# A four-class inverse transform, the bias in TensorE's sums and a new order of the batches, in a Hyena block with a mixture of experts

## The chip, the cores and the metric

The kernel runs on one NeuronCore of a Trainium2 chip (trn2). The metric is the time of one execution on the device, in microseconds (us), as the median of several runs. TensorE (PE in the profile, PEld for its weight loads), VectorE (DVE), ScalarE (ACT), GpSimd (POOL) and SyncE (SP) each run their own program in order, and wait for one another by counting semaphores.

## The reference

One layer on x of shape [8, 512, 256] in float32. First a Hyena block with a residual and a norm, then a mixture of experts with a residual and a norm:

```python
u = x @ W_in + b_in                                # 3 * 256 channels
uc = u[t-2] * w0 + u[t-1] * w1 + u[t] * w2 + b     # short convolution along t
x0, x1, v = split(uc); v = v * x1
k = gen_filter(...)                                # small network of sines
v = irfft(rfft(pad(v)) * conj(rfft(k)))[:, :512] + filter_bias
x = layernorm(x + (v * x0) @ W_out + b_out)        # per token, 256 values

probs = softmax(x @ gate_w.T); top_w, top_idx = top_k(probs, 4)     # 16 experts
moe = sum over the 4 of w2[e] @ (silu(w1[e] @ x) * (w3[e] @ x)) * top_w / sum(top_w)
shared = sw2 @ (silu(sw1 @ x) * (sw3 @ x))
out = layernorm(x + moe + shared)
```

## The kernel before

The work has two parts. The first goes batch by batch (8 batches of 512 tokens): Hyena block, norm, gate, shared expert, and the scattering of each token's row, four times, into a table in DRAM sorted by expert. The second takes 144 tiles of 128 rows from that table, runs each through its expert in split float32 (a high and a low half per operand, three products), scatters the results back and sums the parts per token, with the last norm.

In the batch part every engine runs `body(i, q, h)` for i = 0 to 8, in a software pipeline: in body(i) the transform of batch i, the input projection of batch i+1, the gate and shared expert of batch i-1, and the scatters of batches i-2 and i-1. Batch 0 has no gate work, batch 7 no next projection, and body(8) only finishes batch 7's routing. The order on each engine is written out by hand.

TensorE in body(i): `forward` (L774) of both halves of the frequencies (f = 0, 1) for even and odd samples (s = 0, 1) into four banks; the projection `project_u(i+1)` (L796), 36 matmuls with x in two halves xT_hi and xT_lo; the transposes of the normed x1 of batch i-1 (L924); the inverse transform (L887), which takes Y for two halves of the frequencies and two classes of output samples (even and odd) with 256 columns each; `gates` (L936) and `shared_in` (L944); the transposes of z(i+1) (L818); the output projection `project_out` (L828); `shared_out` (L953) and `ranks` (L968). A float32 matmul shows as two records.

VectorE in body(i): for f = 0 and 1, `fold_V` (L1383, L1384) makes the sum and difference of even and odd samples, L1458 to L1464 multiply by the filter's spectrum, and L1472 and L1473 make Y; then the short convolution of batch i+1 (`conv`, L1369), `make_z` (L1376), the gated output yx (L1493), `logits` (L1558, L1560), `top` (L1569 to L1582, the one-hot compare is L1576), `gated` (L1588), `residual` (L1631, L1387) with `norm_var` (L1394 to L1402, six small operations), `add_shared` (L1595), `norm_scales` (L1407, L1409), `slots` (L1603 to L1613, the last a cast to integers) and `end_rows` (L1642 to L1647).

POOL in body(i): scatters 8 to 12 of the 16 of batch i-2 (L715), `round_x(i+2)` (L624, a DMA that rounds x to its high half), `add_bias(i)` (L636, b_out added to the residual's x), its last 3 scatters, `add_tap` and `add_newest` (L643, L648, the last two terms of x0 of batch i+1), `rest_x(i+2)` (L630, the low half of x) and the first 8 scatters of batch i-1. In body(0) it also issues the loads of the experts' high halves (L662, L664). The rounding transfers and these loads share one DMA queue.

ScalarE evicts and rounds, makes the first taps, the norms and the exponentials, and fills the rows to be scattered (`fill_rows`, L1220). The tap of x0 that POOL adds (L1133) is written into `prod`, the tile of the spectral products, so it waits for Y and the products wait for POOL.

## Time and profile before

| | us |
|---|---|
| median of 3 runs | 582.78 (581.8 to 584.52) |
| the profiled execution | 583.77 |
| its span, first to last instruction | 581.9 |
| PE busy | 525.6 (90%) |
| DVE busy | 455.5 (78%) |
| ACT busy | 372.7 (64%) |
| POOL busy | 371.4 (64%) |
| mean granted TensorE clock | 0.957 of full speed |

### The profile page before, as it was taken

Reading aid. Unit: us, or ns where it says so; the run is one execution under the profiler, and the core shown is the slowest. Engines: PE = TensorE matmul, PEld = TensorE weight load, DVE = VectorE, ACT = ScalarE, POOL = GpSimd, SP = SyncE. Lnnn points to the kernel's source line nnn. Section 1 sums busy time; section 2 is a strip of 40 time slices with the busy share of each in tenths; the row PEclk is TensorE's granted clock in tenths of the full one; section 3 lists DMA queues with packets and bytes.
Section 4 is the critical chain, followed back from the end, with each engine's and each line's share of the span. In section 5 each row is a group of like instructions: output and inputs, shape, how many; then the busy total and the mean of one; then the engine's idle time right before and its main releaser. Section 6 shows DMA issues by size and latency. Waiting matters only on the chain. (4 is left out here: it accounts for less than half of the span.)

```text
span 581.9 us, 11116 instructions
## 1 busy us (share of the span) xinstructions
PE 525.6 (90%) x3164; PEld 460.1 (79%) x3165; DVE 455.5 (78%) x1063; ACT 372.7 (64%) x769; POOL 371.4 (64%) x337
## 2 busy tenths in 40 slices
PE   5999999999999999999778499999999998999655
PEld 2788888877878778787656399999999897998633
DVE  5878897989989899897869785555555887787854
ACT  4737576838668386584509166777777685876742
POOL 0172224787877878777676777777676675767730
PEclk9999999999999999999896799999999997999866
DMA  7639122562523324322983976666568998999975
GB/s 254 202 90 393 60 73 71 191 208 87 145 100 128 127 86 147 102 91 83 340 275 107 295 224 184 208 196 190 181 190 270 353 290 304 301 328 341 377 289 167
DMA packets 72375, 117.10 MB, mean 201 GB/s; under 512 B 10006, under 2 KB 54103, under 8 KB 72026
## 3 DMA queue, kind: packets, MB, share of 16 engines
q1 hardware_dynamic: 43114, 62.38, 34.4%
q0 software_dynamic: 21136, 45.76, 22.9%
q10 hardware_dynamic: 8080, 8.41, 4.1%
q8 instruction: 22, 0.36, 0.3%
q14 instruction: 23, 0.19, 0.1%
HBM read 72.87 MB, written 47.87 MB: 207 GB/s over the span
## 5 line engine op out<-in xcount | busy, mean ns | idle before, releaser
L743 POOL DMA_INDIRECT token_parts<-ty,goes x144 | 141.6, 983 | 59.8 <-issue 30.8
L715 POOL DMA_INDIRECT expert_rows<-row,slot x112 | 127.5, 1138 | 46.1 <-issue 31.2
L984 PE MATMUL bank<-w_hi,xtT_hi 128*128 x288 | 88.4, 307 | 8.6 <-DVE xtT_lo L1716 8.6
L985 PE MATMUL bank<-w_lo,xtT_hi 128*128 x288 | 81.8, 284 | 0.0
L986 PE MATMUL bank<-w_hi,xtT_lo 128*128 x288 | 81.6, 283 | 0.0
L774 PE MATMUL bank<-zt,mats 128*128 128x256 f32 x256 | 58.4, 383 | 5.1 <-DVE slot L1613 5.1
L984 PEld LDWEIGHTS bank<-w_hi,xtT_hi 128*128 128x128 f32 x288 | 55.4, 192 | 8.9 <-issue 8.8
L1254 ACT ACTIVATE ty<-bank,xt 128x256 f32<-128x256 f32 x144 | 60.4, 472 | 0.1
L887 PE MATMUL bank<-mats,Y 128*128 128x256 f32 x256 | 58.3, 387 | 1.7 <-DVE Y L1473 1.7
L774 PEld LDWEIGHTS bank<-zt,mats 128*128 128x128 f32 x256 | 47.8, 190 | 13.1 <-DVE slot L1613 7.1
L1716 DVE TENSOR_TENSOR xtT_lo<-bank,xtT_hi 128x512 fp32r<-128x512 f32 x72 | 49.3, 686 | 9.9 <-ACT xtT_hi L1243 9.8
L887 PEld LDWEIGHTS bank<-mats,Y 128*128 128x128 f32 x256 | 49.1, 194 | 8.8 <-issue 1.8
L985 PEld LDWEIGHTS bank<-w_lo,xtT_hi 128*128 128x128 f32 x288 | 55.7, 193 | 0.0
L986 PEld LDWEIGHTS bank<-w_hi,xtT_lo 128*128 128x128 f32 x288 | 55.6, 193 | 0.0
L1701 DVE TENSOR_TENSOR taT_lo<-bank,taT_hi 128x256 fp32r<-128x256 f32 x72 | 30.1, 419 | 30.1 <-ACT taT_hi L1230 29.0
L984 PE MATMUL bank<-w_hi,taT_hi 128*128 x144 | 47.5, 330 | 5.0 <-DVE taT_lo L1701 4.9
L1236 ACT ACTIVATE tsl<-bank 128x256 f32<-128x256 f32 x72 | 28.0, 389 | 36.3 <-PE bank L986 36.2
L1243 ACT CAST xtT_hi<-bank 128x512 fp32r<-128x512 f32 x72 | 42.5, 592 | 9.4 <-PE bank L1034 6.5
L1034 PE MATMUL bank<-ident,xt 128*128 128x128 f32 x288 | 44.2, 275 | 2.8 <-DMA xt<-expert_rows 2.7
L1121 ACT ACTIVATE up<-bank,chan 128x512 f32<-128x512 f32 x48 | 33.1, 689 | 19.8 <-PE bank L796 16.5
L986 PE MATMUL bank<-w_hi,taT_lo 128*128 x144 | 41.2, 286 | 0.0
L1709 DVE TENSOR_TENSOR ta<-bank,tsl 128x256 f32<-128x256 f32 x72 | 30.1, 418 | 13.9 <-ACT tsl L1236 13.9
(211 smaller groups left out, 1348.6 us busy)
## 6 DMA issues: line engine op xcount, KB each, us to landing
xt<-expert_rows SPq DMA_DIRECT2D x144, 129.0 KB, 3.3
row<-token_parts SPq DMA_DIRECT2D x21, 640.0 KB, 6.6
row_last<-token_parts SPq DMA_DIRECT2D x7, 640.0 KB, 6.5
xT<-in_xT SPq DMA_DIRECT2D x8, 512.0 KB, 4.5
xtok<-in_x SPq DMA_DIRECT2D x8, 512.0 KB, 3.4
w_hi<-in_w POOLq DMA_DIRECT2D x1, 4096.0 KB, 17.0
w_lo<-in_w SPq DMA_DIRECT2D x4, 1024.0 KB, 11.4
xT_hi<-in_xT POOLq DMA_DIRECT2D x7, 512.0 KB
```

What stands on the lines that cost most here:

```text
L715: pool.indirect_dma_start(out=rows_d, out_offset=bass.IndirectOffsetOnAxis(ap=slot[q][:, n:n + 1], axis=0), in_=src[:, n // TOPK, n % TOPK ...
L743: pool.indirect_dma_start(out=parts_d, out_offset=bass.IndirectOffsetOnAxis(ap=goes[:, q_ * UNROLL + u:q_ * UNROLL + u + 1].bitcast(U32), ...
L774: mm = te_.matmul(ps[:, part * D:(part + 1) * D], fwd[:, 2 * s + t, part * NF * P + f * P:part * NF * P + (f + 1) * P], src[:, 2 * s + t, ...
L887: mm = te_.matmul(bank[4 + c][:, s * 2 * P:(s + 1) * 2 * P], Y[:, f, s, part * D + c * P:part * D + (c + 1) * P], inv[:, part * NF + f, s ...
L984: te_.matmul(ps, x_hi, w_hi, start=first, stop=False)
L985: te_.matmul(ps, x_hi, w_lo, start=False, stop=False)
L986: return te_.matmul(ps, x_lo, w_hi, start=False, stop=last)
L1034: mm = te_.transpose(bank[j % 2][:, (a * DC + c) * P:(a * DC + c + 1) * P], xt[:, at, c * P:(c + 1) * P], ident[:, :])
L1121: sc.activation(up[n][:, 2:], bank[n % 2][:, :], ACT.Identity, bias=b_in[:, m:m + 1]).then_inc(act_u, 1)
L1243: sc.copy(xtT_hi[:, v % 2, :, :, :].rearrange("p a c t -> p (a c t)"), bank[v % 2][:, :]).then_inc(t_xhi, 1)
L1254: sc.activation(ty[:, u, :], bank[6 + v % 2][:, n * D:(n + 1) * D], ACT.Identity, scale=xt[:, q_ * UNROLL + u, D:D + 1]).then_inc(t_yc, 1)
L1716: ve.tensor_tensor(xtT_lo[:, v % 2, :, :, :].rearrange("p a c t -> p (a c t)"), bank[v % 2][:, :], xtT_hi[:, v % 2, :, :, :].rearrange("p ...
```

## The change

Inverse transform. The frequencies of the upper half are taken in mirrored order, so that Y of the two halves can be added and subtracted before the inverse. The output samples fall into four classes (sample number modulo 4) with 128 columns each, and each class needs one sum or difference of Y: 16 matmuls of 128 columns instead of 16 of 256. VectorE makes two more operations of 1024 elements for it. yx reads its bank in the new order of samples.

Bias. b_out is split into three bf16 parts on VectorE (`split_bias`, eight operations on 3 partitions in body(0)), and TensorE adds it with a matmul of three rows ahead of each pair in `project_out`. `add_bias` on POOL goes.

Norms. `norm_var` becomes four `bn_aggr` operations; ScalarE's square root adds the epsilon. The residual's statistics follow each half. The last norms change in the same way.

Order. TensorE takes the transposes of x1 after four of the six pieces of the projection, and the gates and the shared expert's first product ahead of the inverse, with the logits in bank 7; VectorE takes `logits` ahead of `make_z`. POOL takes `round_x` first, then all eight remaining scatters of batch i-2, then `rest_x`, then the adds of x0, with the last tap behind VectorE's rows, four scatters, the last add and four more scatters. ScalarE fills two of the four row blocks in the next body. The tap of x0 gets a tile of its own (`taps`). `slots` writes integers straight from its reduction, and `end_rows` drops one operation.

```diff
-GROUPS = (range(8), range(8, 13), range(13, TT * TOPK))
+GROUPS = (range(4), range(4, 8), range(8, TT * TOPK))
...
# POOL, body(i)
+                if two_next(i):
+                    round_x(i + 2)
                 if third:
                     pool.wait_ge(pe_x1T, DC * i)
-                    scatters(i - 2, q, groups_of(i - 2)[1])
...
+                    if has_this(i):
+                        pool.wait_ge(act_row, TT * (i - 1))
+                        scatters(i - 2, q, groups_of(i - 2)[2])
...
                 if has_next(i):
                     pool.wait_ge(dve_z, DC * (i + 2))
-                if not is0(i) and has_this(i):
-                    add_bias(i)
-                if third and has_this(i):
-                    scatters(i - 2, q, groups_of(i - 2)[2])
+                if two_next(i):
+                    rest_x(i + 2)
                 if has_next(i):
                     add_tap(i + 1, 1 - q, 0)
                     add_newest(i + 1, 1 - q, 0)
+                if is0(i):
                     add_tap(i + 1, 1 - q, 1)
-                    pool.wait_ge(ln_var, i + 1)
                     add_newest(i + 1, 1 - q, 1)
-                if two_next(i):
-                    if is0(i):
-                        pool.wait_ge(ln_nmr, 1)
-                    else:
-                        pool.wait_ge(dve_slot, SLOT_N * (i - 1) + 3)
-                    rest_x(i + 2)
-                if not is0(i):
+                else:
                     pool.wait_ge(dve_slot, SLOT_N * i)
-                    pool.wait_ge(dve_row, 3 * i)
-                    if not (isinstance(i, int) and i >= B - 1):
-                        pool.wait_ge(act_row, TT * i)
+                    pool.wait_ge(dve_row, ROW_N * i)
+                    if has_next(i):
+                        add_tap(i + 1, 1 - q, 1)
+                        pool.wait_ge(act_row, TT * i - 2)
                     pool.sem_inc(pool_seen, 1)
                     scatters(i - 1, 1 - q, groups_of(i - 1)[0])
+                    if has_next(i):
+                        add_newest(i + 1, 1 - q, 1)
+                        scatters(i - 1, 1 - q, groups_of(i - 1)[1])
...
# TensorE
                 for t in range(TT):
+                    te_.matmul(bank[4 + t // 2][:, (t % 2) * D:(t % 2 + 1) * D], ones_mask[0:TERMS, :], bias_rows[:, :],
+                               start=True, stop=False)
...
+            def inverse(i):
+                after(pe_e, dve_r, 2 * i)
+                for at, r in enumerate((3, 0, 1, 2)):
+                    if at < 2:
+                        pe_e.wait_ge(dve_Y, YN * (i + 1) - 1 + at)
+                    for c in range(DC):
+                        for part in range(2):
+                            kind = (part, 1, 1 - part, 0)[r]
+                            mm = te_.matmul(bank[4 + c][:, r * P:(r + 1) * P],
+                                            Y[:, kind, r % 2, part * D + c * P:part * D + (c + 1) * P],
+                                            inv[:, part, r * P:(r + 1) * P], start=(part == 0), stop=(part == 1))
+                        if at == QUAD - 1:
+                            mm.then_inc(pe_y, 1)
...
# VectorE
+            def split_bias():
+                steps = 0
+                for n in range(TERMS):
+                    whole = bias_rest[:, n - 1, :] if n else bout
+                    after(dve, bias_split, steps)
+                    ve.tensor_copy(bias_part[:, n, :], whole).then_inc(bias_split, 1)
+                    steps += 1
+                    if n < TERMS - 1:
+                        dve.wait_ge(bias_split, steps)
+                        ve.tensor_tensor(bias_rest[:, n, :], whole, bias_part[:, n, :], ALU.subtract).then_inc(bias_split, 1)
+                        steps += 1
+                dve.wait_ge(bias_split, steps)
+                ve.tensor_scalar(bias_rows[:, :], bias_part[:, 0, :], ident[0:TERMS, 0:1], None, ALU.mult).then_inc(bias_split, 1)
+                for n in range(1, TERMS):
+                    steps += 1
+                    dve.wait_ge(bias_split, steps)
+                    ve.scalar_tensor_tensor(bias_rows[:, :], bias_part[:, n, :], ident[0:TERMS, n:n + 1], bias_rows[:, :],
+                                            ALU.mult, ALU.add).then_inc(bias_split, 1)
...
+                if f:
+                    near, far = split(Y[:, 1, :, :]), prod[:, :, :, D:].rearrange("p h s d -> p s h d")
+                    dve.wait_ge(dve_Y, YN * i + 4)
+                    ve.tensor_tensor(split(Y[:, 0, :, :]), near, far, ALU.add).then_inc(dve_Y, 1)
+                    dve.wait_ge(dve_Y, YN * i + 5)
+                    ve.tensor_tensor(near, near, far, ALU.subtract).then_inc(dve_Y, 1)
...
                     for n in range(0, VC, 2):
                         conv(i + 1, n)
+                    if not is0(i):
+                        logits(i, 7)
                     make_z(i + 1)
+                if is0(i):
+                    split_bias()
...
+                for t in range(TT):
+                    dve.wait_ge(ln_bn, TT * n + t + 1)
+                    ve.bn_aggr(out=mv[:, t, :], in_=stats[:, t, :]).then_inc(ln_mv, 1)
```

## Rows read from the trace of the kernel before

**Rows 1.** Busy time by stretch: us, each engine (instructions), granted clock, DMA, GB/s.

```profile
59.50:93.90 34.40, 34.40 (x170) 28.57 (x168) 30.30 (x65) 20.58 (x32) 10.16 (x7) 1.00 0.14 47
...
236.90:272.80 35.90, 34.77 (x175) 28.66 (x172) 32.44 (x74) 24.17 (x36) 28.09 (x24) 1.00 0.25 88
```

**Rows 2.** Waits between 60 and 273 us: who for whom, total, times, longest.

```profile
PE bank L774 <- DVE slot L1613: 5.1, 5, 1.3
...
DVE r L1631 <- PE bank L828: 14.4, 13, 1.5
```

**Rows 3.** Timeline of TensorE in a steady batch: start, us, engine, line, operation, tiles.

```profile
110.70 7.07 PE L887 MATMUL bank<-mats,Y 128*128 128x256 f32 x32
117.61 1.85 PE L936 MATMUL bank<-gate,x1T 128*128 128x16 f32 x16
...
123.77 3.62 PE L828 MATMUL bank<-w_out,yx 128*128 128x256 f32 x16
...
129.13 0.67 PE L774 MATMUL bank<-zt,mats 128*128 128x256 f32 x2
```

**Rows 4.** Timeline of VectorE in the same batch and the start of the next.

```profile
100.37 0.69 DVE L1383 TENSOR_TENSOR V<-even,bank 128x512 f32<-128x512 f32 x1
...
107.76 1.23 DVE L1458 TENSOR_TENSOR prod<-V,spec 128x1024 f32<-128x1024 f32 x1
...
119.07 1.40 DVE L1493 SCALAR_TENSOR_TENSOR yx<-bank,chan,x 128x512 f32<-128x512 f32 x2
...
120.64 0.22 DVE L1560 TENSOR_TENSOR lg<-bank,lmax 128x64 f32<-128x64 f32 x1
...
122.63 0.81 DVE L1576 TENSOR_TENSOR onehot<-eidx,i 128x256 f32<-128x256 f32 x1
...
136.17 0.69 DVE L1383 TENSOR_TENSOR V<-even,bank 128x512 f32<-128x512 f32 x1
```

**Rows 5.** Groups by line and form: count, then busy us and mean ns of one.

```profile
L1607 DVE TENSOR_TENSOR onehot<-onehot,slot_e 128x256 f32<-128x256 f32 x8 | 3.3, 417 | 0.0
...
L1395 DVE TENSOR_TENSOR msum<-stats 128x4 f32<-128x4 f32 x15 | 2.3, 155 | 0.0
```

**Rows 6.** Timelines of POOL and VectorE where POOL runs an elementwise operation.

```profile
133.38 2.35 POOL L630 TENSOR_TENSOR xT_lo<-xT,xT_hi 128x1024 fp32r<-128x1024 f32 x1 [1.07 <-DVE onehot L1607]
...
133.79 1.98 DVE L1613 CAST slot<-slot_f 128x16 uint32<-128x16 f32 x1
...
129.59 0.99 DVE L1394 TENSOR_TENSOR mdiff<-stats 128x4 f32<-128x4 f32 x1
...
65.02 2.30 DVE L1458 TENSOR_TENSOR prod<-V,spec 128x1024 f32<-128x1024 f32 x1
```

**Rows 7.** Timeline of POOL: the first scatter of a batch, and what follows thirteen.

```profile
101.35 1.05 POOL L715 DMA_INDIRECT expert_rows<-row,slot  x1 [1.64 <-DVE dest L1647]
...
119.98 0.79 POOL L624 DMA_DIRECT2D xT_hi<-in_xT  x1
```

**Rows 8.** Timeline of the first batch, and a DMA issue (KB, us to landing).

```profile
34.68 2.35 POOL L636 TENSOR_TENSOR xtok<-xtok,bout 128x1024 f32<-128x1024 f32 x1
...
38.73 1.16 POOL L664 DMA_DIRECT2D w_hi<-in_w  x1
...
w_hi<-in_w POOLq DMA_DIRECT2D x1, 2048.0 KB, 20.4
...
55.96 3.72 PE L828 MATMUL bank<-w_out,yx 128*128 128x256 f32 x16
```

**Rows 9.** Busy time by stretch near the end of the batches, columns as in rows 1.

```profile
302.90:306.30 3.40, 0.00 (x0) 0.00 (x0) 3.04 (x10) 2.19 (x6) 0.85 (x1) 0.99 0.24 86
306.30:316.50 10.20, 8.53 (x31) 7.49 (x32) 9.35 (x41) 9.64 (x13) 6.92 (x7) 0.50 0.21 70
```

**Rows 10.** Timeline of the last batch: TensorE's inverse and VectorE's residual.

```profile
286.07 8.82 PE L887 MATMUL bank<-mats,Y 128*128 128x256 f32 x32 [1.75 <-DVE Y L1473]
...
300.15 1.29 DVE L1631 TENSOR_TENSOR r<-bank,xtok 128x512 f32<-128x512 f32 x2 [3.06 <-POOL xtok L636]
```

More of the change, by code:

```diff
@@ L44 @@
 NF = L // 2 // P
+QUAD = L // P
 HF = 64
@@ L410, in x1_bank @@
         def x1_bank(i, c):
-            return c if is_end(i) else 6 + c
+            if is_end(i):
+                return c
+            return 4 + c if has_this(i) else 6 + c
         def zT_bank(i):
@@ L902, in body @@
                 elif not is0(i):
-                    gates(i)
+                    gates(i, 0 if is_end(i) else 7)
                     shared_in(i)
+                if has_this(i):
+                    inverse(i)
+                if is_end(i):
+                    ranks(i, 6)
+                    project_out(i)
                 if has_next(i):
@@ L1098, in net_sin, with copy_x1T, short_conv @@
                 sc.activation((h1T, h2T[0:HF, :])[n], arg, ACT.Sin).then_inc(k_sin, 1)
-            def short_conv(i, q):
+            def copy_x1T(i):
+                for c in range(DC):
+                    act.wait_ge(pe_x1T, 2 * (i - 1) + c + 1)
+                    sc.copy(x1T[:, c, :], bank[x1_bank(i, c)][:, :]).then_inc(act_x1T, 1)
+            def short_conv(i, q, between=None):
                 def first_tap(n):
@@ L1124, in short_conv @@
                         first_tap(n - 1)
+                    if between and n == VC - 1:
+                        between()
                     if is0(i) and n in (0, 3):
@@ L1179, in body @@
                 if has_next(i):
-                    short_conv(i + 1, 1 - q)
-                if not is0(i):
-                    for c in range(DC):
-                        act.wait_ge(pe_x1T, 2 * (i - 1) + c + 1)
-                        sc.copy(x1T[:, c, :], bank[x1_bank(i, c)][:, :]).then_inc(act_x1T, 1)
+                    short_conv(i + 1, 1 - q, None if is0(i) else lambda: copy_x1T(i))
+                elif not is0(i):
+                    copy_x1T(i)
+                if is_end(i):
+                    fill_rows(i - 2, q, range(2, TT))
                 if not has_this(i):
@@ L1526, in body @@
                 if not is0(i):
-                    logits(i)
                     top(i)
@@ L1688, in table @@
                         ve.sem_inc(tab_made, 1)
-            batches(dve, body, 3, B - 3)
+            for i in range(B + 1):
+                body(i, i % 2, i // 2)
             def turn(g, j, q, h):
```

219 lines of the change are left out of this document (94 added, 125 removed).

## The prediction

> **What bounds the kernel now.** I read the busy time by stretch first, one stretch from each start of TensorE's forward transform to the next. The second batch takes 34.4 us, the five after it together 178.9, or 35.8 each, and from 272.8 us on come the last batch and the tiles [rows 1]. In a steady stretch TensorE is busy for 34.8 us of it, at granted clock 1.00, and VectorE for 32.5. The waits say what the rest is: TensorE's one wait between 60 and 273 us is for VectorE's slots, 5 times and 5.1 us together; VectorE waits for the output projection, 13 times and 14.4 us [rows 2]. So the batches run on TensorE, with VectorE close behind. A change that takes from TensorE and gives to VectorE gains only as far as VectorE has room, and must be followed along VectorE's program.
>
> **TensorE's side.** The inverse transform is 32 records in 7.07 us, or 0.216 apart [rows 3]. The change keeps 32 records and halves their columns to 128. The gates load weights of the same size for 16 columns, 16 records in 1.85 us, so a load costs 0.112 when nothing covers it; 128 columns are half of 0.216, 0.108. I take 0.112: 3.6 us, a gain of 3.3 a batch. The bounds are 0.108 and 0.216, the latter if a load isn't hidden behind the shorter stream. The four bias products stream 256 columns in bf16; the projection's records, at 0.216 for half of such a float32 product, bound one from above; I take half, 0.11, so 0.45 together (0.2 to 0.9). Of TensorE's 34.8 us a batch, 31.9 stay.
>
> **VectorE's side.** The four classes need two more operations of 1024 elements. The products of that size take 1.23 [rows 4]: 2.5 us with their waits, and both stand ahead of the inverse. The logits, 0.4 now between yx and the top four, move ahead of the products z, and so ahead of the gated output yx. Behind yx the change removes the cast of the slots, two of the six small variance operations and one row operation, 0.6 together. The aggregation isn't in the trace; it lies between the 0.15 that a small operation shows when nothing holds it up and the 0.42 of one of 256 elements [rows 5], four a batch; I take the low end, as it reads six numbers. The statistics between the two residual halves fall into the wait for the projection [rows 2].
>
> **What sets the steady period then.** Follow one turn. From the forward's start to the first fold: 16 records at 0.216 and 0.25 of tail and signal, 3.7. From the fold at 100.37 to the end of yx at 120.47 it is 20.1 now [rows 4]; with 2.5 and 0.4 it is 23.1. The inverse is no longer late: TensorE comes to it 21.2 after the forward's start (31.9 less what stands behind it), and its input is there after 3.7 + 14.8 = 18.5. From the projection's start to the next forward it is 129.13 - 123.77 = 5.4 [rows 3], with the bias 5.8. Sum 32.6 a turn, above TensorE's 31.9. VectorE's work behind yx is 15.7 now, up to the fold at 136.17 [rows 4]; less 2.2 of waits for the projection, 3.0 of holds (below), 0.9 for the logits and their exponential, and 0.6 removed, it is 9.0 and ends 0.5 ahead of the next fold. So VectorE's chain becomes the bound, and TensorE waits for z and yx, some 1.5 us a turn.
>
> **What POOL holds up.** A VectorE operation that reads two tensors of SBUF, or copies within it, stands still while POOL runs an elementwise operation: the cast of sixteen numbers took 1.98 and ended with POOL's 2.35, a small variance operation 0.99, the one-hot compare 0.81, a product 2.30 instead of 1.23 [rows 4, 6]. The old order pays 1.8 + 0.8 + 0.4 = 3.0 a steady turn. The new order moves POOL's operations. The first late tap ends ahead of the first product and costs nothing. The last add of x0 (1.09) comes four scatters later. Scatters come 1.43 apart, 13 in 18.6 us [rows 7], so it falls 7 us behind the fold, into the products, where nearly every operation reads two tensors: +1.0 a turn (0 if it met a fold). Then come four scatters, the rounding transfer, eight scatters: the low half of x starts 25.6 behind the fold. The compare stands at 23.1 + 1.0 + 1.2 = 25.3. If the compare is first, nothing is lost; if the low half is, it holds the compare for 2.4, of which 0.5 is free: +1.9. They lie 0.3 apart, so I take half, 0.9. Steady turn: 32.6 + 1.0 + 0.9 = 34.5, five of them 172.5 against 178.9 now: **-6.4** (bounds -15.9 with no hold, -1 with both). The second batch has no add in its products; its compare meets a tap: 33.3 against 34.4, **-1.1**.
>
> **The first batch pays.** Here TensorE has no gates to run, and the projection starts right behind yx at 55.96 [rows 8]. On that path come the 2.5 of the classes and the whole splitting of the bias, eight dependent operations of 256 elements. A product of that size takes 0.42 [rows 5], a copy perhaps half: between 1.7 and 3.7 us, I take 3.2. That is +5.7, and +0.45 for the bias products. POOL may make it worse. Without its bias add (2.35) the expert weights are issued that much sooner; they now land at 38.73 + 20.4 = 59.1 [rows 8], then at 57, with the rounded x behind them in the queue. The low half, now first in POOL's order behind z, so starts at 57, just when the splitting does, with four adds behind it: 2.4 + 2 x 1.27 + 2 x 1.09 = 7.1. If the engines take turns, one operation each, all of it lies on VectorE's path; if POOL comes late, none. I take 4.7. TensorE meanwhile stands some 8 us but for two short pieces. After such a stand, 302.9 to 306.3 without a matmul, the granted clock was 0.50 for 10.2 us [rows 9]; half of a projection at half rate costs 1.7 (0 to 3.5). Sum: **+12.6** (6.2 to 16.8).
>
> **The last batch and behind.** The old residual waits 3.06 us for POOL's bias add [rows 10], of which 1.0 counts, since the projection's second half comes only 2 us earlier; that goes. Y ends 2.5 later, and the logits wait 1.2 for gates, but the fold starts 2 sooner. The inverse, ahead of which TensorE now stands idle, may run at half rate, as it partly did (8.82 us instead of 7.07) [rows 10]. I take +1.5 (-1 to +4.5). From there VectorE's chain to the first tile saves a cast, two variance operations and the row operations, 0.5, and the end of the kernel 0.4. The tiles are TensorE's and change in nothing. Together **+0.6**.
>
> **Sum.** 12.6 - 1.1 - 6.4 + 0.6 = +5.7 us. The profiled execution took 583.77 (span 581.9 and 1.87 around it), 0.99 above the median of 582.78; 583.77 + 5.7 = **589.5**.
>
> **Rivals.** (1) Faster: POOL and VectorE miss each other. The point from which it decides is POOL's start of the low half in the first batch: behind 60 us the splitting is free (first batch +7.9 with the clock), and where the add of x0 and the compare go clear in the steady turns too, these give -15.9: 583.8 + 7.9 - 1.1 - 15.9 + 0.6 = 575.3; with the add alone held, 580. For it: the landing at 57 is an estimate from the queue's order alone. Against it: the holds of the old steady turns stand in every one of them. Chance 0.24. (2) The low half wins in every steady turn: 33.6 + 1.9 = 35.5, hardly less than now, and 595. The 0.3 us between the two speak for it as much as against. 0.18. (3) TensorE's new wait, 1.5 us a turn, halves its clock in each: 1.7 more for part of a projection, five times 8.5, 598. For it: an idle time of 1.75, with shorter ones before it, was enough to slow the last inverse [rows 10]. Against: the five present waits for the slots, up to 1.3 us each, left the stretches at 1.00 [rows 1, 2]. The Trainium skill (TensorE: Matmul & The Clock Gate, HAM oscillation — how this bites in real kernels) says that a loop which makes the array wait in each turn can pay the half rate anew in each turn; by that rule the sum is this rival's, and by the trace so far it isn't, at waits of this length. 0.12. (4) The change doesn't do what it says: 128 columns take as long as 256, since loads aren't hidden; TensorE then needs 35.2 a turn and the steady gain is below 3: 594. 0.06. The forecast keeps 0.40.
>
> **How the numbers follow.** The forecast alone reaches from 583 to 594, by the bounds of the first batch. The range takes in most of rival 1, rivals 2 and 4 and part of 3: 577 to 598. Half a per cent, 2.9 us, is what a measurement of this kernel can tell from no change. Faster by more is rival 1 but for its slow end, and little else: 0.23. Within it lie the low third of the forecast and that slow end: 0.20. The rest, 0.57, is slower.
>
> **What would show it.** The inverse at 32 records in 3.6 us; forward starts 33 to 36 apart from the third on; the first batch's projection between 61 and 69 instead of 55.96, behind a splitting of some 3 us, its operations stretched where POOL runs; one stretched product of about 2.2 us in each steady turn; the low half near the one-hot compare; the residual of the last batch without its wait for POOL. Wrong would be: a first batch that ends near 60, steady turns of 32.6 or below, an aggregation of several tenths of a us each, or a granted clock of 0.5 within the steady turns, which the old kernel doesn't have.

## The result and the profile after

The changed kernel takes 603.54 us (median of 10 runs, 598.37 to 609.20), the kernel before 583.00 (581.8 to 586.8) in the same session. The ratio is 1.0331, with an interval of 1.0294 to 1.0368: slower. The profiled execution took 601.26 us, 17.5 more than the 583.77 of before; the forecast was 5.7 more.

First the page of the changed kernel, its span and its busy times. TensorE is as busy as before, VectorE 18 us more.

```profile
span 599.4 us, 11134 instructions
## 1 busy us (share of the span) xinstructions
PE 526.4 (88%) x3196; PEld 450.7 (75%) x3197; DVE 473.8 (79%) x1035; ACT 374.6 (62%) x769; POOL 364.4 (61%) x329
```

Then the busy times by stretch, again from each start of the forward transform to the next, columns as in [rows 1].

```profile
33.90:77.00 43.10, 30.15 (x130) 23.78 (x129) 33.58 (x44) 14.21 (x21) 12.29 (x9) 0.80 0.63 171
77.00:110.70 33.70, 33.09 (x175) 26.46 (x173) 31.63 (x69) 20.58 (x32) 5.48 (x4) 1.00 0.14 47
110.70:145.80 35.10, 33.04 (x176) 26.42 (x173) 32.61 (x70) 24.36 (x36) 26.80 (x22) 1.00 0.52 181
145.80:182.80 37.00, 34.97 (x179) 27.20 (x176) 35.47 (x66) 24.39 (x36) 26.84 (x22) 0.95 0.35 115
182.80:217.50 34.70, 33.19 (x180) 26.56 (x176) 33.10 (x77) 24.38 (x36) 26.14 (x21) 1.00 0.37 122
```

The first batch takes 43.1 us instead of 27.4 (59.5 less 32.1, where the forward transform starts in the two traces), and TensorE works in only 30.2 of them, at a mean granted clock of 0.80. The second gains 0.7. The five steady turns last 35.1, 37.0, 34.7, 36.9 and 34.7 us, 178.4 together where they were 178.9: two kinds of turn, a short and a long one, the long ones at clock 0.95. In the short ones TensorE does 33.0 to 33.2 us of work, where it was 34.8 [rows 1], so it has the time that the shorter inverse gave it, less what the bias products take, and idles.

The first batch on TensorE's timeline (start, duration, line, operation, and in brackets how long it stood idle and for whom), which answers to [rows 8]:

```profile
51.19 5.52 PE L916 MATMUL bank<-mats,Y 128*128 128x128 f32 x32 [2.03 <-DVE Y L1515]
58.96 1.22 PE L820 MATMUL bank<-ident,vc 128*128 128x128 f32 x8 [2.25 <-DVE vc L1399]
68.85 0.39 PE L831 MATMUL bank<-bias_rows,ones_mask 3*128 3x256 bf16 x1 [8.67 <-DVE yx L1541]
...
76.98 0.59 PE L776 MATMUL bank<-zt,mats 128*128 128x256 f32 x2
```

TensorE stands idle for 8.67 us ahead of the projection, and the projection then takes 8.1 us, from 68.85 to 76.98. A stretch of the same view of busy times tells why, with a second one from a long steady turn:

```profile
62.10:75.70 13.60, 6.85 (x15) 3.82 (x15) 8.00 (x10) 0.07 (x1) 4.44 (x4) 0.50 0.00 1
174.70:178.10 3.40, 3.40 (x9) 1.85 (x7) 3.37 (x9) 1.32 (x2) 3.38 (x3) 0.50 0.22 78
```

The clock was at 0.50, 1.2 GHz, for nearly the whole projection. What TensorE waited for stands on VectorE's timeline of the same time, and beside it GpSimd's:

```profile
58.82 0.27 DVE L1444 CAST acc<-r 3x256 bf16<-3x256 f32 x1
59.13 0.41 DVE L1448 TENSOR_TENSOR acc<-r,acc 3x256 f32<-3x256 f32 x1
59.58 2.32 DVE L1444 CAST acc<-acc 3x256 bf16<-3x256 f32 x1
61.93 1.37 DVE L1448 TENSOR_TENSOR acc<-acc 3x256 f32<-3x256 f32 x1
...
67.41 1.39 DVE L1541 SCALAR_TENSOR_TENSOR yx<-bank,chan,x 128x512 f32<-128x512 f32 x2
```

```profile
59.17 2.58 POOL L642 TENSOR_TENSOR xT_lo<-xT,xT_hi 128x1024 fp32r<-128x1024 f32 x1 [9.02 <-DMA xT_hi<-in_xT]
61.72 1.30 POOL L648 TENSOR_TENSOR x<-x,taps 128x512 f32<-128x512 f32 x1
```

This is the splitting of the bias, 8.6 us from 58.82 to 67.41. The same CAST takes 0.27 alone and 2.32 while GpSimd makes the low half; after that the engines take turns, one operation each.

A long steady turn on TensorE, which answers to [rows 3]; its waits and VectorE's over all batches from 60 to 289 us (who for whom, total, times, longest), which answer to [rows 2]; and VectorE and GpSimd in the same turn, which answer to [rows 4, 6]:

```profile
167.13 3.73 PE L916 MATMUL bank<-mats,Y 128*128 128x128 f32 x32
172.88 1.22 PE L820 MATMUL bank<-ident,vc 128*128 128x128 f32 x8 [2.02 <-DVE vc L1399]
174.12 0.28 PE L831 MATMUL bank<-bias_rows,ones_mask 3*128 3x256 bf16 x1
174.33 1.75 PE L834 MATMUL bank<-w_out,yx 128*128 128x256 f32 x4
...
180.84 1.97 PE L966 MATMUL bank<-sw,aT 128*128 128x256 f32 x8
```

```profile
DVE r L1671 <- PE bank L834: 9.8, 5, 4.9
...
PE bank L820 <- DVE vc L1399: 9.4, 6, 2.0
```

```profile
155.62 2.07 DVE L1510 TENSOR_TENSOR Y<-prod 128x512 f32<-128x512 f32 x1
...
156.03 1.10 POOL L653 TENSOR_TENSOR x<-x,up 128x512 f32<-128x512 f32 x1
...
175.29 4.10 DVE L1623 TENSOR_TENSOR onehot<-eidx,i 128x256 f32<-128x256 f32 x1
...
175.53 2.36 POOL L642 TENSOR_TENSOR xT_lo<-xT,xT_hi 128x1024 fp32r<-128x1024 f32 x1
177.84 1.26 POOL L648 TENSOR_TENSOR x<-x,taps 128x512 f32<-128x512 f32 x1
...
183.28 0.36 DVE L1417 BATCH_NORM_AGGREGATE mv<-stats 128x2 f32<-128x6 f32 x4
```

The inverse is as short as forecast, 3.73 us. (In the first batch it took 5.52, at clock 0.50 for most of it, but it ended at 56.7, well ahead of the splitting.) TensorE's old wait for the slots is gone; a new one for z, 9.4 us in six turns, has come, and VectorE's for the projection has shrunk to 9.8, half of it in the first batch. In the turn shown TensorE waits 2.02 us for z, and its clock then falls for half of the projection, which lasts 6.7 us. One sum of products takes 2.07 us instead of 0.69 beside GpSimd's add, and the one-hot compare 4.10 instead of 0.40. In the short turns the compare is through before the low half starts and the clock stays at 1.00. The four aggregations take 0.36 together.

### The profile page after: what moved, and what is told of

Same layout as the page of the kernel before. It is cut to its first block, busy times and chain, and to the rows that moved or that the text cites. A ratio compares the mean times of both kernels' runs of the same rounds, so it can differ in the third digit from the quotient of the medians.

```text
span 599.4 us, 11134 instructions
## 1 busy us (share of the span) xinstructions
PE 526.4 (88%) x3196; PEld 450.7 (75%) x3197; DVE 473.8 (79%) x1035; ACT 374.6 (62%) x769; POOL 364.4 (61%) x329
## 4 chain that ended last, share of the span: by engine, by line
PE 47%; DVE 33%; DMA 8%; ACT 5%; issue 4%; POOL 1%; SPq 1%; POOLq 0%; ACTq 0%; DVEq 0%
PE bank L776 7%; PE bank L834 7%; PE bank L997 6%; PE bank L999 6%; PE bank L998 6%; PE bank L1047 4%; DMA xt<-expert_rows 3%; DVE vc L1392 3%; DVE prod L1494 3%; PE bank L966 3%; DVE prod L1493 3%; DVE x1c L1392 3%; DMA token_parts<-ty,goes 2%; PE bank L1020 2%; DVE Y L1510 2%
## 5 line engine op out<-in xcount | busy, mean ns | idle before, releaser
L745 POOL DMA_INDIRECT token_parts<-ty,goes x144 | 143.2, 994 | 58.5 <-issue 26.9
L717 POOL DMA_INDIRECT expert_rows<-row,slot x112 | 136.6, 1220 | 38.8 <-issue 30.9
L776 PE MATMUL bank<-zt,mats 128*128 128x256 f32 x256 | 57.0, 381 | 0.0
L1740 DVE TENSOR_TENSOR taT_lo<-bank,taT_hi 128x256 fp32r<-128x256 f32 x72 | 30.1, 418 | 30.2 <-ACT taT_hi L1252 27.7
L1227 ACT ACTIVATE sd<-mv,eps 128x4 f32<-128x4 f32 x8 | 2.4, 297 | 69.1 <-DVE mv L1417 69.1
L1140 ACT ACTIVATE up<-bank,chan 128x512 f32<-128x512 f32 x48 | 33.1, 690 | 15.3 <-PE bank L798 12.2
L834 PE MATMUL bank<-w_out,yx 128*128 128x256 f32 x128 | 42.0, 457 | 0.0
L1748 DVE TENSOR_TENSOR ta<-bank,tsl 128x256 f32<-128x256 f32 x72 | 30.2, 419 | 14.9 <-ACT tsl L1258 14.9
```

Of the source, the lines that this page charges most:

```text
L717: pool.indirect_dma_start(out=rows_d, out_offset=bass.IndirectOffsetOnAxis(ap=slot[q][:, n:n + 1], axis=0), in_=src[:, n // TOPK, n % TOPK ...
L745: pool.indirect_dma_start(out=parts_d, out_offset=bass.IndirectOffsetOnAxis(ap=goes[:, q_ * UNROLL + u:q_ * UNROLL + u + 1].bitcast(U32), ...
L776: mm = te_.matmul(ps[:, part * D:(part + 1) * D], fwd[:, 2 * s + t, part * NF * P + f * P:part * NF * P + (f + 1) * P], src[:, 2 * s + t, ...
L834: mm = te_.matmul(bank[4 + t // 2][:, (t % 2) * D:(t % 2 + 1) * D], yx[:, c, t * P:(t + 1) * P], w_out[:, c, :], start=False, stop=(c == D ...
```

## The experiments

Three causes are on the table: the bias (its splitting in the first batch, its products in every batch), GpSimd's new order (holds of VectorE), and the transform itself (TensorE idle, clock down). Each run below undoes or does one of them; "..." in a diff stands for lines left out. Ratios are to the kernel before, run beside it.

**The splitting, earlier.**

```diff
# VectorE, ahead of the batches
             ve.tensor_copy(tri[:, :], tri_f).then_inc(tri_made, 1)
+            split_bias()
# body(i)
-                if is0(i):
-                    split_bias()
```

> The split of the bias row moves from the first batch (58.8 to 67.4 us in the changed kernel's trace, 8.5 us, one VectorE operation after another held by a GpSimd operation) to the preamble, where VectorE stands idle between 35.5 and 37.6 us and GpSimd is done with its low half. My theory: the 8.5 us were all on the path, because the combination of the first batch waits behind the split, and the idle TensorE then ran its first output projection at half rate (8.2 us instead of 4.9). So the first body shrinks from 43.1 to 31 to 35 us, and the whole kernel from 601 to 590 to 593 us in the profile; about 1 us is paid back in the preamble. Rival: the combination would wait for GpSimd's four additions of x0 anyway (they end near 67 us because they alternate with VectorE), then the first body shrinks by under 3 us and the time stays at 598 or above.

Measured: 596.19 us, ratio 1.0258 [1.0179, 1.0338]; 7.4 less than the changed kernel by the medians, and 590.94 in the profile. The first body is 33.3 us instead of 43.1, as expected. Its busy times, and TensorE's projection there:

```profile
34.10:67.40 33.30, 28.00 (x129) 23.27 (x129) 29.00 (x44) 14.21 (x21) 11.11 (x9) 0.90 0.82 221
```

```profile
62.45 0.28 PE L831 MATMUL bank<-bias_rows,ones_mask 3*128 3x256 bf16 x1
...
67.44 2.75 PE L776 MATMUL bank<-zt,mats 128*128 128x256 f32 x12
```

The projection now runs at the full clock, 5.0 us from 62.45 to 67.44. The splitting itself takes 4.2 us in its new place and pushes the first fold from 37.60 to 39.79, so the price there was 2.2 us and not 1. In this run's turn from 101.10 the compare was held for 4.10 us while the clock stayed at 1.00, and the turn still took 36.9 us: the hold alone makes a long turn.

```profile
101.10:138.00 36.90, 33.46 (x179) 26.46 (x176) 35.37 (x65) 24.37 (x36) 26.85 (x22) 1.00 0.50 172
```

```profile
130.59 4.10 DVE L1622 TENSOR_TENSOR onehot<-eidx,i 128x256 f32<-128x256 f32 x1
```

So it was in the two runs with idle products below, whose steady part is that of the changed kernel: the clock stayed at 1.00 in all steady turns of these three executions, the compare was held in two turns of each, and the five turns took 178.3 to 178.6 us, where the changed kernel took 178.4 with the clock falling in two. The falls in the steady turns so cost the changed kernel nothing that shows: its long turns are the hold's.

**The low half behind the compare.**

```diff
# GpSimd, body(i)
                 if two_next(i):
+                    if not is0(i):
+                        pool.wait_ge(dve_top, TOP_N * (i - 1) + TOP_N - 1)
                     rest_x(i + 2)
```

> GpSimd's low half waits, from the second batch on, until VectorE's one-hot compare of the same batch is done. In the changed kernel that compare was held for about 3.7 us in two of the five steady turns (through the low half and the first x0 addition behind it), and in both TensorE's granted clock fell to half for 3.4 us. My theory: without the hold these two turns go from 37 to about 35 us each, and the time falls by 3 to 5 us; the low half starts about 1 us later in turns where it was ahead and nobody waits for it. Rival: the hold moves to the operation behind the compare (the maximum over the one-hot mask or the gated product), which then runs beside the low half, and the time stays within 1.5 us of the changed kernel.

Measured: 607.98 us, ratio 1.0461 [1.0383, 1.0539]. The theory fell, and its rival too. The hold is gone, in the first long turn as everywhere, but that turn is as long as ever. VectorE's compare, TensorE's projection and the busy times of that turn:

```profile
136.92 0.40 DVE L1625 TENSOR_TENSOR onehot<-eidx,i 128x256 f32<-128x256 f32 x1
```

```profile
134.43 1.22 PE L822 MATMUL bank<-ident,vc 128*128 128x128 f32 x8 [1.97 <-DVE vc L1401]
...
138.03 1.92 PE L836 MATMUL bank<-w_out,yx 128*128 128x256 f32 x4
```

```profile
107.40:144.20 36.80, 34.73 (x179) 27.29 (x176) 32.76 (x71) 24.36 (x36) 26.78 (x22) 0.95 0.51 172
```

TensorE's wait for z is still there, 1.97 us, the clock falls at 136.2, and the residual waits for the slow projection. So each of the two, the held compare and the clock, makes a long turn by itself, and where they meet they cover one another. The turns took 36.8, 35.2, 36.8, 35.2 and 38.3 us, the long ones with a fall of the clock. That nothing was gained is settled by this; what the run lost beyond it, 4 us, lies in the last turn and behind the batches, and wasn't followed.

**No bias.** The output bias is left out.

```diff
# VectorE, body(i)
-                if is0(i):
-                    split_bias()
# TensorE, project_out
...
-                    te_.matmul(bank[4 + t // 2][:, (t % 2) * D:(t % 2 + 1) * D], ones_mask[0:TERMS, :], bias_rows[:, :],
-                               start=True, stop=False)
...
```

> The output bias is left out altogether: no split of its row, no bias products; everything else as changed. My theory: the bias is the whole loss. Of the 18 us in the profile the first batch gives back about 12 (8.5 of the split, 3 to 4 of the first projection at half rate) and each of the seven other projections 1.2 to 1.3 us (4.9 back to 3.6), so 580 to 583 us, equal to the kernel before within 0.5%. Rival: the new order of GpSimd's work (all row scatters ahead of the low half, x0's additions later in the turn) or the four-class transform carries a part of the loss of its own; then the time stays above 588 us.

Measured: 580.88 us, ratio 0.9948 [0.9904, 0.9993]. As the theory had it, the loss is gone without the bias: 22.7 us (603.54 - 580.88). The first body took 31.3 us in the profiled execution and the two turns with neither a held compare nor a fall of the clock 33.2 and 33.3, 1.4 to 1.9 less than the short turns of the changed kernel. The other causes are still there, though. In that execution (586.08 us, the longest of its ten) the clock fell in three steady turns, and in one of them the compare was held for 4.09 us as well:

```profile
199.30:236.30 37.00, 33.33 (x175) 27.56 (x172) 35.47 (x66) 24.57 (x36) 27.75 (x23) 0.95 0.35 114
```

So this run doesn't show the bias to be the only cause; the next one gets back a half of the loss with the bias in place.

**The last add of x0 beside the fold.**

```diff
-GROUPS = (range(4), range(4, 8), range(8, TT * TOPK))
+GROUPS = (range(2), range(2, 8), range(8, TT * TOPK))
# GpSimd, body(i)
+                        pool.wait_ge(dve_prod, 2 * (NF * (i + 1)) + 2)
                         add_newest(i + 1, 1 - q, 1)
```

> GpSimd's last addition of x0 (the newest tap of the second half) waits until VectorE has done the first class's products of the next batch, with only two scatters instead of four ahead of it, so that it falls beside the second fold, which reads PSUM, instead of beside the two sums of the products, where it held an operation of 0.69 us for 2.05 us (in two turns one of 0.95 us for 2 us). My theory: VectorE saves 1.0 to 1.4 us in each of seven turns, and as VectorE's products lead to the inverse transform the time falls by 5 to 9 us. Rival: the addition holds the fold, or what follows it, for as long, and the time stays within 2 us of the changed kernel.

Measured: 592.81 us, ratio 1.0196 [1.0130, 1.0262], 10.7 less than the changed kernel, more than expected. All steady turns are 33.7 to 33.8 us. The busy times of one with TensorE's wait for z in it, and VectorE beside GpSimd's add:

```profile
143.80:177.60 33.80, 33.19 (x179) 26.55 (x175) 31.62 (x71) 24.39 (x36) 26.07 (x23) 1.00 0.38 126
```

```profile
169.42 1.22 PE L821 MATMUL bank<-ident,vc 128*128 128x128 f32 x8 [0.59 <-DVE vc L1400]
```

```profile
152.39 0.68 DVE L1407 TENSOR_TENSOR V<-even,bank 128x512 f32<-128x512 f32 x1
...
153.59 0.68 DVE L1511 TENSOR_TENSOR Y<-prod 128x512 f32<-128x512 f32 x1
```

```profile
152.57 1.08 POOL L653 TENSOR_TENSOR x<-x,up 128x512 f32<-128x512 f32 x1 [1.59 <-DVE prod L1500]
```

The add runs from 152.57 to 153.65, and the fold, which reads a bank of PSUM, isn't stretched by it. VectorE comes to its products, to z and to the compare 1.4 us sooner: TensorE's wait for z shrinks from 2.0 to 0.6 us, the clock doesn't fall in any steady turn, and the compare is 2.7 us ahead of the low half. A part of that distance is GpSimd's: with the add in its new place the low half starts 30.8 us behind the turn's start, where it was 29.7 in the two long turns. So one edit took away the hold of 1.4 us and with it both the held compare and the fall of the clock. The turn is now TensorE's work, 33.1 to 33.2 us, and 0.6 of waiting.

**Both edits.** The diffs of the first and the last run above, together.

> Both edits that helped alone: the split of the bias row in the preamble, and x0's last addition beside the second fold. My theory: they act in different places, the one in the first body (43.1 to 33.3 us when made alone) and the other in the five steady turns (33.8 us each, all of it TensorE work, 33.1 to 33.2 us busy), so the gains add: from the changed kernel's 603.5 us median about 7 to 10 and 10 to 11 us come off, 583 to 587, about the kernel before. Rival: with one cause gone the other engine sets the turn and part of the second gain is lost; then 588 or more.

Measured: 583.42 us, ratio 1.0003 [0.9970, 1.0036]: the kernel before and this one can't be told apart. The gains add, 9.4 us for the splitting (592.81 - 583.42).

**Fewer bias products, the splitting first**, in the kernel with both edits.

```diff
# TensorE, project_out
...
+                    if t % 2 == 0:
+                        te_.matmul(bank[4 + t // 2][:, :].rearrange("p (a d) -> p a d", a=2), ones_mask[0:TERMS, :],
+                                   bias_rows[:, :].unsqueeze(1).broadcast_to([TERMS, 2, D]), start=True, stop=False)
...
-                                        start=False, stop=(c == DC - 1))
+                                        start=False, stop=(c == DC - 1 and t % 2 == 1))
# VectorE, ahead of the batches
             make_z(0)
+            split_bias()
# GpSimd, ahead of the batches
             pool.wait_ge(dve_z, DC)
+            pool.wait_ge(bias_split, BIAS_SPLIT)
```

> As the kernel with both edits, with two more: the bias is written by one product of 512 columns for two tiles instead of two of 256 with others between them (two a batch instead of four), and the split stands ahead of the folds of the filter's spectrum with GpSimd's first additions waiting for it. My theory: the steady turn is TensorE's work alone, and each bias product that was between pairs of fp32 products cost 0.31 to 0.32 us; two fewer a batch take 0.4 to 0.65 us off each of eight batches, 33.2 us a turn, and the new place of the split takes another 1 to 2 us off the start: 576 to 581 us, under the kernel before. Rival: VectorE, 31.6 us busy in a turn of 33.8, with what it waits for, becomes the bound, or one product of 512 columns costs as much as two; then the turn stays at 33.7 us and the gain is under 2 us beyond both edits.

Measured: 579.20 us, ratio 0.9935 [0.9899, 0.9971]: far below the changed kernel, and below the kernel before by 0.3 to 1.0%, a small difference. The steady turns are 33.2 to 33.3 us. One of them, and its projection on TensorE's timeline:

```profile
132.40:165.60 33.20, 32.48 (x174) 26.41 (x172) 32.19 (x70) 24.40 (x36) 27.03 (x23) 1.00 0.40 129
```

```profile
159.36 0.39 PE L834 MATMUL bank<-bias_rows,ones_mask 3*128 3x512 bf16 x1
...
163.75 1.89 PE L969 MATMUL bank<-sw,aT 128*128 128x256 f32 x8
```

From the projection's start to the next product it is 4.39 us; it was 4.99 with four bias products (210.57 to 215.56 in the changed kernel) and 3.46 without any (123.77 to 127.23 before). The ends of these stretches, before and in the changed kernel:

```profile
127.23 1.89 PE L953 MATMUL bank<-sw,aT 128*128 128x256 f32 x8
```

```profile
210.57 0.28 PE L831 MATMUL bank<-bias_rows,ones_mask 3*128 3x256 bf16 x1
...
215.56 1.89 PE L966 MATMUL bank<-sw,aT 128*128 128x256 f32 x8
```

A bias product of 256 columns so costs 0.38 where it stands, one of 512 columns 0.47. The splitting takes 3.1 us here, with GpSimd kept out.

**The transform alone.** The kernel before with the new constants, the two class sums and the 32 products of 128 columns.

> The kernel before, with the four-class inverse transform alone (its constants, two class sums more on VectorE, 32 inverse products of 128 columns instead of 256); bias, variance, scatters and taps as before. In the kernel before TensorE was busy 34.8 us of a turn of 35.2 to 36.1, VectorE 32.1 to 32.7. My theory: TensorE loses 3.3 us of work and VectorE gains 2.4, so VectorE with its holds becomes the bound, at about 35 us a turn, and TensorE idles behind the inverse until the next batch's z is there; the time is 578 to 586 us, about as before, with the first body longer by 2.5 us. Rival: the transform's 3.3 us come off the turn; then 570 us or less.

Measured: 595.48 us, ratio 1.0209 [1.0135, 1.0283]. Neither theory nor rival: the transform by itself costs 13 us. (In the profiled execution 3.0 of the 13.2 lie ahead of the first batch, where the clock was at its lower level in a part of the first input projection; that this comes from the change isn't shown.) TensorE's wait for Y between 67 and 287 us, one turn on its timeline, and that turn's busy times:

```profile
PE bank L892 <- DVE Y L1484: 18.0, 6, 3.2
```

```profile
159.70 5.83 PE L892 MATMUL bank<-mats,Y 128*128 128x128 f32 x32 [2.89 <-DVE Y L1484]
```

```profile
139.80:176.90 37.10, 33.62 (x175) 27.92 (x173) 34.07 (x74) 24.27 (x36) 28.65 (x24) 0.95 0.37 115
```

TensorE comes to the inverse at 156.8, and VectorE's first class sum ends at 159.6. The clock then fell in four of the five steady turns and in the second batch's, so the short inverse took 5.83 us. The turn without a fall took 35.5, near the 35 that I expected: I had counted idle time, but behind the inverse and not ahead of it, and no fall of the clock.

**The router and shared expert behind the inverse**, in the kernel with both edits.

```diff
# TensorE, body(i)
-                elif not is0(i):
-                    gates(i, 0 if is_end(i) else 7)
+                elif is_end(i):
+                    gates(i)
                     shared_in(i)
                 if has_this(i):
                     inverse(i)
+                if not is0(i) and has_next(i):
+                    gates(i, 7)
+                    shared_in(i)
...
```

> The kernel with both edits, with TensorE's router products and the shared expert's first products put back behind the inverse transform, where the kernel before has them. There, with the four-class transform alone, TensorE stood idle for about 3 us ahead of every inverse and its clock fell in nearly every turn. My theory: the shorter inverse pays only because this 5.2 us of other work stands ahead of it while VectorE makes the four classes. Behind it, TensorE waits 1.3 us or more for the classes (159.9 to 161.2 us in the trace of the kernel with x0's last addition beside the fold), then comes to the next z and the projection 0.7 us late or more: turns of 34.4 to 35.5 us instead of 33.75, and over 36 where the clock falls, so 588 to 598 us. Rival: the place doesn't matter, VectorE's chain covers it, and the time stays within 2 us of 583.

Measured: 591.36 us, ratio 1.0158 [1.0085, 1.0231], 7.9 us above the kernel with both edits. Turns of 34.6 us, in the range, without a fall of the clock. TensorE's waits between 102 and 274 us:

```profile
PE bank L922 <- DVE Y L1522: 5.9, 5, 1.3
```

The place of this work is a part of the transform's gain: ahead of the inverse it fills the time that VectorE needs for the classes.

**Idle products ahead of the first projection**, in the changed kernel, first 28, then 18.

```diff
# TensorE, body(i), ahead of project_out
+                if is0(i):
+                    pe_e.wait_ge(act_u, UC * 2)
+                    for n in range(28):
+                        te_.matmul(bank[0][:, 0:D], ident[:, :], w_out[:, n % 2, :], start=True, stop=True)
```

> The changed kernel, with 28 idle products of 256 columns on TensorE into a free bank between the first batch's transposes and its output projection (60.2 to about 68 us, where TensorE stood idle for 8.7 us). My theory: the granted clock then doesn't fall at 62.1 us, and the first projection takes 4.9 us instead of 8.2: the first body falls from 43.1 to about 40 us and the time by 3 us, to about 600 by the median; the rest of the first body's loss, the split itself, stays. Rival: the clock falls there whatever TensorE does, and nothing changes, or the products end late and add up to 1 us.

> The changed kernel again with idle products on TensorE ahead of the first batch's output projection, now 18 instead of 28. One took 0.437 us, not the 0.28 I had reckoned with, so 28 of them ended 3.4 us after the combination, which took back what the clock gave: the projection behind them took 5.0 us instead of 8.2. 18 take 7.9 us, from about 59.5 or 60 us to the end of the combination. My theory: the first body is now 39.5 to 40.5 us instead of 43.1, and the time 2 to 4 us under the changed kernel. Rival: what was gained there is lost elsewhere in the batch (GpSimd's additions still end near 66.7 us), and the first body stays above 42.

Measured: 603.55 us, ratio 1.0346 [1.0257, 1.0436], with 28, and 599.53, ratio 1.0284 [1.0212, 1.0356], with 18. With 28 the clock stayed up from the idle products on and the projection took 5.0 us, but it started 3.4 us late, since each product took 0.437 us: the first body was 43.3 us. With 18 it is 40.4, and the time falls by 4.0, near the 3.1 that the projection's slower clock had cost (8.1 less 5.0). So the clock's part of the first batch's loss is separate from the splitting's.

**The kernel before without its bias.** GpSimd's bias addition is left out, and with it the bias.

```diff
# GpSimd, body(i)
...
-                if not is0(i) and has_this(i):
-                    add_bias(i)
# VectorE, residual
-                dve.wait_ge(pool_xb, i + 1)
+                dve.wait_ge(ld_xtok, 16 * (i + 1))
```

> The kernel before, with the output bias left out: GpSimd's addition of the bias to the tokens (2.35 us a batch) is gone, nothing in its place. My theory: the old place cost little, since only one small variance operation a batch is held by it (0.99 us instead of 0.15) and TensorE's 34.8 us set the turn: 0 to 1 us a turn, so 576 to 583 us; the change so gave up a cost of at most 6 us for one of 20. Rival: GpSimd's addition held back the whole turn through its queue; then 574 us or less.

Measured: 579.11 us, ratio 0.9951 [0.9918, 0.9985], and turns of 35.2. The bias in its old place cost 3.2 us, in its new one 22.7. Without the bias the two kernels, 579.11 and 580.88, can't be told apart: their intervals overlap. So everything else in the change, in the order that it came in, brought nothing that these runs can tell, and the 20 us are lost only with the bias there. They aren't the bias's alone, since one add moved gets back 10.7 of them with the bias in place.

**Idle products in the first batch of the fastest version.**

```diff
# TensorE, body(i)
+                if is0(i):
+                    warm(5)
                 if has_this(i):
                     inverse(i)
+                if is0(i):
+                    warm(4)
...
+            def warm(count):
+
+                for n in range(count):
+                    te_.matmul(bank[7][:, 0:D], ident[:, :], w_out[:, n % 2, :], start=True, stop=True)
```

> The fastest version so far (split of the bias first, x0's last addition beside the fold, one bias product per bank) with idle products in the first batch: five ahead of the inverse and four behind it, where TensorE stood idle for 2.6 and 1.9 us and its clock then fell for 3.4 us twice. My theory: the clock stays at its upper level through the inverse (5.8 us becomes 3.7) and the projection, but the inverse ends while VectorE still makes z, so only the projection's part is won: the first body falls from 32.7 to 31.0 to 31.8 us, the time by 1 to 2 us, 577 to 578.5 by the median. Rival: the clock falls at the same place anyway, then no difference.

Measured: 578.53 us, ratio 0.9943 [0.9909, 0.9976]. The first body is 31.3 us instead of 32.7, at clock 1.00 throughout, as expected; by the intervals it can't be told from the version without these products.

## Why the prediction was wrong, step by step

The direction was right and the size was not: +5.7 us in place of +17.5 in the profiled executions. The gap of 11.8 lies in two of the four terms: the first batch, with the start ahead of it, 4.9 (forecast +12.6, measured 17.5 by the start of the second batch's forward transform, 77.0 against 59.5) and the five steady turns 5.9 (-6.4, measured -0.5). The second batch was 0.4 off, the last batch and what lies behind it 0.6.

**Right.** The inverse of 32 records in 3.6 us (3.73). The aggregation at the price of a small operation (four in 0.36). VectorE's chain as the new bound of the steady turn, with TensorE waiting for z. The splitting on the path of the first batch, GpSimd and VectorE taking turns there: 3.2 + 4.7 forecast, 8.6 measured, and 3.1 where GpSimd was kept out. That they met was luck in part: the low half started at 59.2 and not at 57, and the splitting came as late. One stretched product a turn from the add of x0: 1.0 forecast, 1.0 to 1.4 measured. The residual of the last batch without its wait for GpSimd.

**Wrong: the price of the bias products.** "I take half, 0.11, so 0.45 together (0.2 to 0.9)". They cost 1.53 a batch (4.99 less 3.46), beyond the upper bound. I priced the columns of one product alone, from the projection's records, which follow one another. A three-row bf16 product between float32 pairs costs more than its columns: 0.38 with 256 of them and 0.47 with 512. Why it does isn't shown. Over five turns this is 5 x 1.08 = 5.4 of the 5.9 us that the steady turns missed, as it lies on the path from yx to the next forward transform. With it the short turns come out: 32.6 + 1.1 + 1.0 to 1.4 for the add of x0 = 34.7 to 35.1, as measured, and without the bias the turns with neither a held compare nor a fall of the clock are 1.4 to 1.9 shorter.

**Wrong: the clock in the first batch.** "half of a projection at half rate costs 1.7 (0 to 3.5)". The whole projection but its last quarter ran at 0.50 and took 8.1 us, where 5.0 is its length at the full clock; the runs with idle products and with the early splitting both showed the 5.0. That is 3.1 where I took 1.7; with the bias products' extra 1.1 it is 2.5 of the 4.9. Another 0.7 is the splitting, and 1.8 the start: the forward transform of the first batch began at 33.9 instead of 32.1. Most of this last part isn't shown to be the change's: in the changed kernel's trace the filter's first transform, from 24.24 on, ran at the lower clock and took 5.41 where it was 3.72 before, and with the same work ahead of the batches the run with the low half behind the compare took 3.72 for it and began at 32.5. 1.2 of the 1.8 are this fall, which came in some executions and not in others.

**Half right: the compare.** I took half of a hold of 1.9 in each turn, 4.5 in five. It was held in two of five, by 3.7 us each, since the held compare waited for the first addition of x0 too, and in both turns the clock fell as well; two turns of 2.2 to 2.4 us more make 4.6. The sum fitted by luck, the picture didn't: the rivals "the low half wins" and "the clock halves" each came true in the same two turns, and as the second run shows, taking the one away leaves the other.

**The range.** Its upper end, 598, was too low by the prediction's own terms. The first batch's upper bound of 16.8 lets only GpSimd's part and the clock vary; with the upper bounds of the splitting (3.7) and of the bias products (0.9) it is 17.7. And the forecast's 583 to 594 joins that bound with the middle of the steady turns, while both came out at their upper ends together: 17.5 and -0.5. The bound of the steady turns with both holds is -1.4 and not -1. With these bounds the sum is 599.6, still under the 601.26 of the profiled execution.

Of the rivals the third leaned on the Trainium skill (TensorE: Matmul & The Clock Gate, HAM oscillation — how this bites in real kernels): a loop that makes the array wait in each turn can pay the half rate anew in each turn. The kernel with the transform alone agrees, with waits of 2.9 to 3.2 us and a fall in four steady turns of five; the changed kernel, with a wait of 1.5 to 2.0 in every steady turn and a fall in two, agrees in part; the three executions with the same steady turns and no fall in any don't.

## What to carry to other kernels

Price a small operation that is put between others by what it does to their sequence, on the engine where it will stand: a cheap row of adds on an engine with room (3.2 us in all) became products of 0.38 us each on the path that sets the turn, 22.7 us with their preparation and the waits that came with them in this order. A one-time preparation belongs where its engine waits for something else, ahead of the loop, and where no elementwise operation of GpSimd runs beside it. A shorter operation on the bounding engine may be worth nothing until other work stands in the time that it leaves: the transform alone cost 13 us, and with router work ahead of it, one 1.1 us add moved beside a PSUM read, and the bias made cheaper, the same transform was part of a version of 579.2 us against 582.5.

## What the runs showed of the hardware that I hadn't expected

VectorE's held compare shows a start of 175.29, ahead of GpSimd's low half at 175.53, and yet ended at 179.39, behind a second GpSimd operation (177.84 to 179.10). In the splitting the engines took turns instead, one operation each. The Trainium skill (SBUF — State Buffer, SBUF: two separate sides) says that of a VectorE operation with two SBUF inputs and a GpSimd operation the one that starts first gets the shared port pair for its whole instruction, and that the other fully blocks. The full stop agrees with the 2.07 us of the product sum, and the 0.68 us of the fold beside the same add agrees with the part on two SBUF inputs. That the earlier one wins doesn't show in this record, nor in that of the early splitting (130.59 and 130.82); the measurement decides, and here the start of a record doesn't tell which engine goes first.

A three-row bf16 product of 256 columns cost 0.38 us between float32 pairs and one of 512 columns 0.47, so most of it is not columns. And TensorE's clock fell behind waits of 2.0 us in two of the three steady turns of the changed kernel that had one (135.7, 170.9 and 242.5 us), and in none of the steady turns of the run with the early splitting, with waits of 1.5 to 2.0. Behind waits of 1.2 to 1.3 us, in each turn of the run with the router work behind the inverse, it never did; but behind one of 1.0 us ahead of the filter's transform it fell in the changed kernel's trace and not in that of the kernel before. So the length of the wait alone doesn't decide, and what else does stays open here.
